# Soft-MoE tail of a language-model tower: slot outputs as columns turned onto rows, and mixing for two batches at a time

### Which function is being tuned?

```python
def _L0_ffn_ref(X, slot_params, scale, W_down, b_down, W_up, b_up):
    ...
    D = jax.nn.softmax(logits, axis=1)
    C = jax.nn.softmax(logits.reshape(b, m, n * p), axis=2).reshape(b, m, n, p)
    X_tilde = jnp.einsum('bmd,bmnp->bnpd', Xn, D)
    H = jax.nn.gelu(jnp.einsum('bnpd,ndh->bnph', X_tilde, W_down) + b_down[None, :, None, :], approximate=False)
    Y_tilde = jnp.einsum('bnph,nhd->bnpd', H, W_up) + b_up[None, :, None, :]
    Y = jnp.einsum('bnpd,bmnp->bmd', Y_tilde, C)
    return Y
...
h = h + _L0_ffn_ref(_layernorm(h, axis=-1), ...)
```

### What was edited?

The slot outputs are made transposed: for each half of the width (96 rows) and each expert one matmul with the weights Wu as the stationary side and the hidden values of all 16 batches (64 columns) as the moving side, so HG is no longer spread out and needs no zeros. ScalarE and VectorE each copy one half from PSUM to YT, reordering the columns by batch; eight transposes through the identity bring them onto rows of two banks, and VectorE and ScalarE each copy two groups to YG. Mixing goes by pairs of batches: the eight matmuls of a pair alternate between the rows of one batch and those of the next, into four banks, and the next pair takes the other four. GpSimd's fills of HG in the experts block are gone; VectorE fills the small HG with ones in the mixing block.

```diff
--- before.py
+++ after.py
@@ -1510,8 +1510,7 @@
         pX = ps("pX", [96, XB, S])
         pL, pC, pD, pT = (ps(n, [P, S]) for n in ("pL", "pC", "pD", "pT"))
         pS = ps("pS", [P, S])
-        Wd, Wu, bd, HG = (keep[k] for k in ("Wd", "Wu", "bd", "HG"))
-        s_hz = sem("hidden_tile_set")
+        Wd, Wu, bd = (keep[k] for k in ("Wd", "Wu", "bd"))
         s_ew = sem("expert_weights")
         s_w, s_sp, s_rt = sem("slots_loaded"), sem("slot_steps"), sem("roots")
         s_n = [sem("x_normed_by_vector"), sem("x_normed_by_gpsimd")]
@@ -1638,10 +1637,6 @@
 
         @block.gpsimd
         def _(pool):
-            pool.memset(HG[:], 0.0).then_inc(s_hz, 1)
-            pool.wait_ge(s_hz, 1)
-            for e in range(EXP):
-                pool.memset(HG[:, :, e, e * SLOT:(e + 1) * SLOT], 1.0).then_inc(s_hz, 1)
             pool.wait_ge(s_sp, TVN["tok"])
             for k in range(HALF, GB):
                 normalise(pool, 0, k, s_n[1])
@@ -1814,7 +1809,7 @@
 
 def mix_block(nc, dram, keep):
 
-    H1, CTA, XTL = keep["H1"], keep["CTA"], keep["XTL"]
+    H1, CTA, XTL, ident = keep["H1"], keep["CTA"], keep["XTL"], keep["ident"]
     G, GB, U = 4, B // 4, 4
     with ExitStack() as ctx:
         def sb(name, shape, dt=F32):
@@ -1823,16 +1818,19 @@
         def sem(name):
             return ctx.enter_context(nc.semaphore(name))
 
-        Wd, Wu, bd, HG = (keep[k] for k in ("Wd", "Wu", "bd", "HG"))
+        Wd, Wu, bd = (keep[k] for k in ("Wd", "Wu", "bd"))
+        HG = sb("HG", [HF + 1, EXP, B * SLOT])
+        YT = sb("YT", [96, KC, B, EXP, SLOT])
         YG = sb("YG", [P, G, D])
         OUT = sb("OUT", [P, U, IB, D])
-        pH = ctx.enter_context(nc.psum_tensor("pH", [HF, 512], F32))
-        pY = ctx.enter_context(nc.psum_tensor("pY", [P, 512], F32))
-        pO = ctx.enter_context(nc.psum_tensor("pO", [P, 6, 512], F32))
-        s_h, s_g, s_y, s_yc, s_m, s_o = (sem(n) for n in (
-            "hidden_ready", "gelu_done", "slot_out", "slot_out_copied", "mixed", "outputs_ready"))
+        pM = ctx.enter_context(nc.psum_tensor("pM", [P, 8, 512], F32))
+        s_on, s_h, s_g, s_t, s_y, s_m, s_o = (sem(n) for n in (
+            "ones_set", "hidden_ready", "gelu_done", "slot_out_columns", "slot_out", "mixed", "outputs_ready"))
+        s_tc = [sem("columns_copied_by_scalar"), sem("columns_copied_by_vector")]
+        s_yc = [sem("slot_out_copied_by_vector"), sem("slot_out_copied_by_scalar")]
         s_od = [sem(f"outputs_written{k}") for k in range(U)]
         block = ctx.enter_context(nc.Block())
+        HID, COLS, ROWS = 0, 1, (3, 0)
 
         @block.sync
         def _(sp):
@@ -1843,26 +1841,40 @@
             for k in range(U):
                 sp.wait_ge(s_od[k], 16 * B // U)
 
+        def copy_columns(engine, c):
+            to = YT[:, c].rearrange("p b e s -> p e b s")
+            at = pM[0:96, COLS + c, :].rearrange("p (e b s) -> p e b s", e=EXP, b=B)
+            return engine.activation(to, at, ACT.Copy) if c == 0 else engine.tensor_copy(to, at)
+
+        def rows_at(half):
+            return pM[:, ROWS[half], 0:2 * D].rearrange("p (g d) -> p g d", g=2)
+
         @block.scalar
         def _(act):
             act.wait_ge(s_h, 1)
+            act.wait_ge(s_on, 1)
             for e in range(EXP):
-                ins = act.activation(HG[0:HF, :, e, e * SLOT:(e + 1) * SLOT],
-                                     pH[0:HF, e * 64:(e + 1) * 64].rearrange("p (b s) -> p b s", b=B),
-                                     ACT.Gelu, bias=bd[:, e:e + 1])
+                ins = act.activation(HG[0:HF, e, :], pM[0:HF, HID, e * 64:(e + 1) * 64], ACT.Gelu, bias=bd[:, e:e + 1])
             ins.then_inc(s_g, 1)
+            act.wait_ge(s_t, 1)
+            copy_columns(act, 0).then_inc(s_tc[0], 1)
+            act.wait_ge(s_y, 2)
+            act.activation(YG[:, 2:4], rows_at(1), ACT.Copy).then_inc(s_yc[1], 1)
 
         @block.vector
         def _(dve):
-            for g in range(0, G, 2):
-                dve.wait_ge(s_y, g // 2 + 1)
-                dve.tensor_copy(YG[:, g:g + 2], pY[:, 0:2 * D].rearrange("p (g d) -> p g d", g=2)).then_inc(s_yc, 1)
+            dve.memset(HG[:], 1.0).then_inc(s_on, 1)
+            dve.wait_ge(s_t, 2)
+            copy_columns(dve, 1).then_inc(s_tc[1], 1)
+            dve.wait_ge(s_y, 1)
+            dve.tensor_copy(YG[:, 0:2], rows_at(0)).then_inc(s_yc[0], 1)
             for b in range(B):
-                dve.wait_ge(s_m, b + 1)
+                dve.wait_ge(s_m, b // 2 + 1)
                 if b >= U:
                     dve.wait_ge(s_od[b % U], 16 * (b // U))
+                at = (4 if b // 2 % 2 == 0 else 0) + 2 * (b % 2)
                 dve.tensor_tensor(OUT[:, b % U].rearrange("p (a i) n -> p a i n", a=2),
-                                  pO[:, 2 * (b % 3):2 * (b % 3) + 2, 0:2 * D].rearrange("p a (i n) -> p a i n", i=2),
+                                  pM[:, at:at + 2, 0:2 * D].rearrange("p a (i n) -> p a i n", i=2),
                                   H1[:, b * IB:(b + 1) * IB, :].rearrange("p (a i) n -> p a i n", a=2),
                                   ALU.add).then_inc(s_o, 1)
 
@@ -1870,38 +1882,45 @@
         def _(pe):
             for e in range(EXP):
                 for c in range(KC):
-                    mm = pe.matmul(pH[:, e * 64:(e + 1) * 64], Wd[:, c, e, :],
+                    mm = pe.matmul(pM[0:HF, HID, e * 64:(e + 1) * 64], Wd[:, c, e, :],
                                    XTL[:, c, :, e * SLOT:(e + 1) * SLOT], start=(c == 0), stop=(c == KC - 1),
                                    skip_group_check=True)
             mm.then_inc(s_h, 1)
             pe.wait_ge(s_g, 1)
-
-            def slot_outputs(g):
-                if g == 2:
-                    pe.wait_ge(s_yc, 1)
+            for c in range(KC):
                 for e in range(EXP):
-                    for k in range(GB):
-                        mm = pe.matmul(pY[NS * k:NS * (k + 1), (g % 2) * D:(g % 2 + 1) * D], HG[:, GB * g + k, e, :],
-                                       Wu[:, e, :], start=(e == 0), stop=(e == EXP - 1), skip_group_check=True)
-                if g % 2:
-                    mm.then_inc(s_y, 1)
-
-            def mix(b):
-                g, k = b // GB, b % GB
-                if k == 0 and g % 2 == 0:
-                    pe.wait_ge(s_yc, g // 2 + 1)
-                if b >= 3:
-                    pe.wait_ge(s_o, b - 2)
+                    mm = pe.matmul(pM[0:96, COLS + c, e * 64:(e + 1) * 64], Wu[:, e, c * 96:(c + 1) * 96], HG[:, e, :],
+                                   start=True, stop=True, skip_group_check=True)
+                mm.then_inc(s_t, 1)
+            for c in range(KC):
+                pe.wait_ge(s_tc[c], 1)
+            for half in range(2):
+                for g in (2 * half, 2 * half + 1):
+                    for c in range(KC):
+                        at = (g % 2) * D + c * 96
+                        mm = pe.transpose(pM[:, ROWS[half], at:at + 96],
+                                          YT[:, c, GB * g:GB * (g + 1)].rearrange("p b e s -> p (b e s)"),
+                                          ident[0:96, 0:96])
+                mm.then_inc(s_y, 1)
+
+            def mix(j):
+                g, k0 = 2 * j // GB, 2 * j % GB
+                if j == 0:
+                    pe.wait_ge(s_yc[0], 1)
+                if j == 1:
+                    pe.wait_ge(s_yc[1], 1)
+                if j >= 2:
+                    pe.wait_ge(s_o, 2 * j - 2)
                 for i in range(IB):
-                    mm = pe.matmul(pO[:, 2 * (b % 3) + i // 2, (i % 2) * D:(i % 2 + 1) * D],
-                                   CTA[NS * k:NS * (k + 1), g, i * P:(i + 1) * P], YG[NS * k:NS * (k + 1), g, :],
-                                   start=True, stop=True, skip_group_check=True)
+                    for k in (k0, k0 + 1):
+                        at = (4 if j % 2 == 0 else 0) + 2 * (k - k0) + i // 2
+                        mm = pe.matmul(pM[:, at, (i % 2) * D:(i % 2 + 1) * D],
+                                       CTA[NS * k:NS * (k + 1), g, i * P:(i + 1) * P], YG[NS * k:NS * (k + 1), g, :],
+                                       start=True, stop=True, skip_group_check=True)
                 mm.then_inc(s_m, 1)
 
-            for g in range(G):
-                slot_outputs(g)
-            for b in range(B):
-                mix(b)
+            for j in range(B // 2):
+                mix(j)
 
 
 def build(nc, dram):
@@ -1926,7 +1945,6 @@
 
         residual_block(nc, dram, keep)
         keep["CTA"] = sb("CTA", [P, 4, S])
-        keep["HG"] = sb("HG", [HF + 1, B, EXP, NS])
         keep["XTL"] = sb("XTL", [96, KC, B, NS])
         keep["Wd"], keep["Wu"] = sb("Wd", [96, KC, EXP, HF]), sb("Wu", [HF + 1, EXP, D])
         keep["bd"] = sb("bd", [HF, EXP])
```

### What does the profiler show before the change?

How to read it: one execution, slowest core, us unless ns; L and a number is a source line. 1 busy time by engine, 2 the same in 40 slices (tenths; PEclk the granted TensorE clock), 3 DMA queues, 4 the chain that set the end, 5 groups by cost and what they waited for, 6 DMA issues and landing times. The chain is left out here.

```text
span 1647.0 us, 50893 instructions
## 1 busy us (share of the span) xinstructions
PE 1340.5 (81%) x17364; PEld 1054.2 (64%) x17364; DVE 1140.9 (69%) x2755; ACT 855.1 (52%) x1682; POOL 998.2 (61%) x1023
## 2 busy tenths in 40 slices
PE   5100533499999999999999999999999999958678
PEld 3000311278878788787878888887878877746447
DVE  1879773467777777777777777777777787726733
ACT  0110363166766667676666767666766654512330
POOL 7768131067777677777777677777777676800820
PEclk9999855589999999999999999999999999955785
DMA  3400088989898989889898988989898962121004
GB/s 87 100 3 0 13 209 274 334 244 283 235 289 249 273 252 265 276 237 303 235 290 249 283 248 268 280 239 298 241 294 245 282 206 71 26 60 47 3 1 154
DMA packets 276411, 327.19 MB, mean 199 GB/s; under 512 B 28108, under 2 KB 270604, under 8 KB 271502
## 3 DMA queue, kind: packets, MB, share of 16 engines
q1 hardware_dynamic: 274194, 323.49, 66.1%
q0 software_dynamic: 2048, 1.18, 0.6%
HBM read 174.01 MB, written 150.51 MB: 197 GB/s over the span
## 5 line engine op out<-in xcount | busy, mean ns | idle before, releaser
L1126 POOL TENSOR_TENSOR X<-X,mx 128x512 f32<-128x512 f32 x768 | 793.5, 1040 | 382.6 <-DVE mx L1255 382.1
L1193 ACT ACTIVATE PT<-TU 128x512 f32<-128x512 f32 x768 | 459.2, 598 | 87.7 <-PE TU L1316 62.8
L1316 PE MATMUL TU<-ident,X 128*128 128x128 f32 x3072 | 466.2, 274 | 5.9 <-POOL X L1126 5.1
L1187 ACT ACTIVATE UK<-UP 128x384 f32<-128x384 f32 (+1 forms) x688 | 301.8, 439 | 286.1 <-PE UP L1278 284.9
L1316 PEld LDWEIGHTS TU<-ident,X 128*128 128x128 f32 x3072 | 366.0, 141 | 28.3 <-POOL X L1126 14.0
L1217 DVE TENSOR_TENSOR XQ<-BI,XQ 128x512 f32<-128x512 f32 x480 | 332.0, 692 | 72.3 <-PE BI L1290 27.5
L1255 DVE CUSTOM_DVE_ANT_1 X<-SC,XQ 128x512 f32<-128x512 f32 x384 | 263.0, 686 | 109.0 <-PE SC L1307 99.1
L1255 DVE CUSTOM_DVE_ANT_0 X<-SC,XQ 128x512 f32<-128x512 f32 x384 | 260.5, 685 | 95.2 <-PE SC L1307 91.4
L1290 PE MATMUL BI<-FX,TT 96*128 96x64 bf16 (+1 forms) x4608 | 302.0, 220 | 27.5 <-DVE XQ L1217 22.7
L1307 PE MATMUL SC<-FX,gB 96*128 96x256 bf16 (+2 forms) x1536 | 303.4, 279 | 5.9 <-DMA gB<-gD_scratch 5.9
L1290 PEld LDWEIGHTS BI<-FX,TT 96*128 96x128 bf16 x4608 | 239.4, 107 | 102.2 <-DVE XQ L1217 100.3
(11 more groups left out here) (208 smaller groups left out, 864.1 us busy)
## 6 DMA issues: line engine op xcount, KB each, us to landing
ubD_scratch<-UK SPq DMA_DIRECT2D x192, 384.0 KB, 6.1
XQ<-ubD_scratch SPq DMA_DIRECT2D x192, 384.0 KB, 5.8
ubD_scratch<-UK SPq DMA_DIRECT2D x192, 256.0 KB, 5.3
XQ<-ubD_scratch SPq DMA_DIRECT2D x192, 256.0 KB, 4.7
gB<-gD_scratch SPq DMA_DIRECT2D x96, 192.0 KB
gB<-gD_scratch SPq DMA_DIRECT2D x96, 128.0 KB
gD_scratch<-gparts SPq DMA_DIRECT2D x48, 192.0 KB, 2.8
gB<-gD_scratch SPq DMA_DIRECT2D x96, 64.0 KB
```

The costliest lines, as they stand in the source:

```text
L1126: pool.tensor_tensor(X[:, s % XR, :], X[:, s % XR, :], mx[:, s % XR:s % XR + 1].to_broadcast([P, S]), ALU.subtract).then_inc(s_sh, 1)
L1187: act.activation(UK[:, v // UG % UR, v % UG, cols], UP[:, cols], ACT.Copy).then_inc(s_uc, 1)
L1193: act.activation(PT[:, u % PR, :], TU[:, u % TB_, :], ACT.Exp, scale=SCALE).then_inc(s_ex, 1)
L1316: mm = pe.transpose(TU[:, u % TB_, jb * P:(jb + 1) * P], X[:, u % XR, jb * P:(jb + 1) * P], ident[:])
```

### How fast was the old version?

| | us |
|---|---|
| time, median of 3 runs | 1651.67 |
| lowest and highest | 1650.53, 1654.81 |
| time of the profiled execution | 1648.82 |
| span of the profiled execution | 1647.0 |
| TensorE matmul busy in the span | 1340.5 (81%) |
| VectorE busy in the span | 1140.9 (69%) |
| hidden values (matmuls on pH), start | 1593.51 |
| last residual addition, start | 1642.94 |

### Faster or slower?

The edit saved 1.1% of the run time.

The new kernel takes 1630.7 us (median of 4 runs, 1629.05 to 1632.97) against 1651.1 us of the kernel before (4 runs, 1647.21 to 1654.81). The medians are 20.4 us apart. The ratio is 0.9887 with a 95% interval of 0.9866 to 0.9908: faster by 1.1%, or 18.7 us. In a later comparison the unchanged new kernel gave 0.9904 (0.9872 to 0.9935), 15.8 us. The profiled executions have spans of 1647.0 and 1629.4 us, 17.6 us apart, and it is this difference that can be laid out by stage.

The account below looks back on a forecast made before the run. The prediction took TensorE's chain through slot outputs and mixing to set the end. It added 15 us for the slot outputs and 2.5 for the mixing: 17.5 us saved, so 1634.2 us, range 1629 to 1640.

Parts of the forecast that it names:

- The size of the slot outputs: Slot outputs on TensorE's chain: 21.1 us become 6.1, between 5 and 8 by the granted clock; 15 us saved.
- The term that missed: Columns of the slot outputs: 32 matmul instructions take 2.2 us, from the hidden values' 1.9 us for 32.
- The copy: Copy between columns and transposes in the slot outputs: 0.7 us, from a 96x512 copy that took 0.685.
- The transposes of the first half: Four transposes in the slot outputs: 1.0 us, with 16 instructions counted for all transposes, where 32 took 4.1 us.
- GpSimd's fills: nothing forecast: GpSimd's fills of HG lie ahead of its wait for VectorE, so removing them gives nothing.
- The mixing: 2.5 us forecast: Mixing by pairs: about 4.8 us given back, less some 2.3 us at first and last pair; net 2.5 us saved.
- two row groups would overlap in part: Mixing on TensorE: if two row groups overlap, even partly, 0.3 us a batch can come back, about 4.8 us.
- without overlap: Mixing by pairs, if the row groups do not overlap: about 2 us lost instead of 2.5 saved.
- the old pace: Mixing of the kernel before: a batch took 24.57/16 = 1.54 us of TensorE against 0.96 of VectorE.
- the write would be the next bound: Mixing, once row groups overlap: the write bounds at 318 GB/s, 1.24 us a batch, 19.8 us for 16 batches.
- The forecast loss of 2.3 us: Mixing by pairs: the first addition waits for a whole pair and the last pair ends with two additions, some 2.3 us.

### Why was the prediction right, and which of its steps missed?

The prediction was 1634 us, a gain of 17.5 us, faster with a chance of 0.96. Measured: 1630.7 us against 1651.1, a ratio of 0.9887 (0.9866 to 0.9908). The profiled spans differ by 17.6 us. The total agrees, but partly by luck: three of its steps were off and made up for one another. It added 15 us for the slot outputs, 2.5 for the mixing and nothing for GpSimd's fills; the profiles show 13.7, 1.9 and 2.0.

**The main cause: the slot outputs were made on the critical path, and there are fewer of them.** 256 matmul instructions that TensorE made in 21.1 us, with nothing behind which to hide, became 32 for the columns and 8 for the transposes with two copies between, 7.3 us in all. From the start of the hidden values to the first matmul of the mixing it took 24.77 us before (1593.51 to 1618.28) and 11.04 after: 13.7 us of the 17.6. With the slot outputs and the fills as before and mixing by pairs, the kernel gained 3.1 us (ratio 0.9981, 0.9967 to 0.9995; 0.8 to 5.4 us). With the new slot outputs and the mixing as before, it kept about 17 us (ratio 0.9896, 0.9867 to 0.9926). So nearly all of the gain lies in the slot outputs and, for a small part, in the fills that went with them.

**The size of the slot outputs: 15 us forecast, 13.7 measured.** The forecast put the new slot outputs at 6.1 us, between 5 at a full clock and 8 at half; they took 7.3. The term that missed is the columns. It was put at 2.2 us at a full clock from the hidden values, which have as many instructions of the same 64 columns. It took 4.94 us. Two things came together. The granted clock fell from 1.00 (2.4 GHz) to 0.50 (1.2 GHz) soon after the start of the columns, behind 1.7 us in which TensorE waited for the gelu; I had allowed for that in part. Where the clock had fallen before, in the run with the fills put back, the hidden values took 3.58 us and the columns 5.38 us. With equal clock (0.50) the columns cost 1.5 times the hidden values, although the moving side has 64 columns in both. Their weights have 96 columns instead of 24, and in the new kernel weight loads were under way in 4.7 of the 4.9 us. That the wider weights are the reason is likely but not shown, since the number of rows differs too (25 against 96) and no run changed the width alone. The copy held, at 0.70 us. The transposes of the first half took 0.9 us against 1.0 forecast, but by luck: the forecast counted 16 instructions for the transposes, two for each, where the trace shows 8, and priced them at a higher clock than the 0.50 they ran at. The Trainium skill, TensorE: Matmul & The Clock Gate, section What's actually happening, says that the throttled state is the default and that activity lifts it. The fall behind a wait agrees with this. The mixing of the kernel before does not: TensorE was busy for 24.6 us without a gap and stayed at 0.50, and here the measurement decides.

**GpSimd's fills: nothing forecast, 2.6 us measured at their place.** The prediction read that the fills lay ahead of a wait of GpSimd and took them as free. They are on no chain by a semaphore, but the first VectorE operation of the block took 3.51 us beside the 3.50 us fill, and 0.20 us without it. With the fills put back into the new kernel it took 3.51 us again. From that operation to the first normalising it is 5.4 us with them in all three traces and 2.8 to 2.9 us in all five without. From there to the hidden values it is 68.1 us in the profiles before and after. So the hidden values start 2.0 us earlier in the profile after: 2.6 us at the head, less 0.6 us by which the block itself began later. In the whole time it could not be resolved (ratio 0.9895, 0.9869 to 0.9920, with the fills). The Trainium skill, SBUF — State Buffer, section SBUF: two separate sides, says that VectorE, in a mode that uses two ports, and GpSimd share a pair of ports as an exclusive lock: the side that starts first holds it for the whole instruction, and the other blocks. The order and the lengths agree with that (the fill from 1519.91 us for 3.50 us, the operation from 1519.95 us for 3.51 us); in which mode the operation ran, the trace doesn't show.

**The mixing: 2.5 us forecast, 1.9 in the profile, by another road.** That two row groups would overlap in part was right: the same 128 instructions filled 18.5 us instead of 24.6, and 26.1 us when the two batches of a pair were made one after the other, with banks and signals unchanged. Of these 26.1 us about 1.5 are waits for additions, and single batches took 24.6; so it is the alternation that overlaps them. The forecast added that without overlap about 2 us would be lost; one after the other, the stretch from the start of the mixing to the end took 31.5 us against 28.7 in the kernel before. The forecast also read the old pace as 24.57/16 = 1.54 us a batch. That includes the time until the first result; the additions followed one another by 1.45 us, so the pace gained 0.24 us a batch and not 0.3. That the write would be the next bound was wrong as a mechanism, though its number fits (1.24 us a batch forecast, 4.86 us for four batches measured, 1.21 each). With half of the bytes written the pace stayed at 4.85 us for four batches. What sets it is a loop between two engines: a pair takes 2.95 us of TensorE until its results are there, two additions take 1.90 us with handovers, and the pair behind the next one waits for both additions. The write runs at 318 GB/s and a share of 1.02, at nearly the same pace, and cost up to 3.2 us in the buffers of the last batches and the last landing (with half of the bytes, 23.6 us from the start of the mixing to the end instead of 26.8). The same mixing took 25.7 to 26.8 us in four profiles, and single batches 28.7 and 30.1; each time the difference lies in the waits for the write's buffers and in its last landing, so the 1.9 us are uncertain by about 1 us. The forecast loss of 2.3 us for a whole first pair and a last pair didn't come in that form: the first addition started 2.98 us behind the mixing, against 2.89 before. The Trainium skill, TensorEngine Tiling (Array Packing), section PSUM Bottleneck, says that after a fourfold speed-up of TensorE by tiling the copy out of PSUM may become the bottleneck. Here the speed-up was 1.33 (24.6 to 18.5 us), and it agrees in part: VectorE's additions, which empty PSUM, are 1.90 us of the loop of 4.86, beside TensorE's 2.95.

The sum by the traces: 13.7 for the slot outputs, 2.0 ahead of them, 1.9 in the mixing and the write, 17.6 us. The blocks ahead of the experts block drift by up to 5.5 us between profiled runs (its first operation started at 1515.2 to 1520.7 us), so single spans are not compared here without their stages. Still open is why the granted clock falls at another moment from run to run, before the hidden values or at different points of the columns, which took 3.16 to 5.38 us for the same instructions.

### What carries over to other kernels?

When a stage of many small matmuls is the only work on the chain, count its instructions: making a result transposed, for all batches at once, and turning it cost 7.3 us instead of 21.1, with two copies on the way. Don't price a matmul by its moving columns alone: with 64 in both, 32 instructions took 5.38 and 3.58 us at the same clock. Before calling work on GpSimd free, look at what VectorE does at the same time: an instruction that grows to the length of its neighbour is held up, though no wait shows it. Two bounds that stand at the same pace can't be told apart by a busy share of 1.02; halve one of them.

### What was not expected of the hardware?

- A fill of 25x4096 f32 on GpSimd (3.50 us) stretched a 128x64 operation of VectorE from 0.20 to 3.51 us, in every trace that had it.
- Four matmuls in a row on each row group, pair by pair, filled 26.1 us, about 1.5 of them waits for additions; in turns between two row groups, 18.5 us; the same order on single batches with a ring of three took 24.6 us.
- At a granted clock of 0.50, 32 instructions with 96 columns of weights took 5.38 us and 32 with 24 columns 3.58 us, for 64 moving columns in both.
